# Two heads to a tile of 32 output rows in linear attention: narrower gather, spread and projection, column sums in two column tiles, new orders

**Profiler page.** One profiled execution on the slowest core, in us unless ns is written; L12 is line 12 of the kernel. 1 busy time (PEld: TensorE's weight loads), 2 busy tenths in 40 slices (PEclk: granted clock), 3 DMA queues, 4 the chain that ended last, 5 costly groups with the idle time before them and its releaser, 6 DMA issues.

```text
span 832.1 us, 18813 instructions
## 1 busy us (share of the span) xinstructions
PE 708.4 (85%) x7751; PEld 318.6 (38%) x7751; DVE 635.7 (76%) x1079; ACT 532.2 (64%) x930; POOL 330.6 (40%) x287
## 2 busy tenths in 40 slices
PE   4665689799989999898989898989989898988773
PEld 2322334244444444443434443444434333433321
DVE  5777869698988888888988888898768895645330
ACT  2334376769686877868686858686766848484630
POOL 4454552325263545354453525263433434121000
PEclk9878899899999999999999999999989999999975
DMA  3223211102021111202030312120110100000001
GB/s 71 55 52 83 47 46 34 33 11 54 19 49 32 45 36 29 52 20 61 8 72 3 69 30 51 31 51 11 44 37 2 34 10 16 15 2 10 7 5 23
DMA packets 78562, 28.30 MB, mean 34 GB/s; under 512 B 70276, under 2 KB 78468, under 8 KB 78468
## 3 DMA queue, kind: packets, MB, share of 16 engines
q1 hardware_dynamic: 75268, 26.43, 14.0%
q10 hardware_dynamic: 3200, 0.58, 0.4%
HBM read 13.28 MB, written 3.05 MB: 20 GB/s over the span
## 4 chain that ended last, share of the span: by engine, by line
PE 57%; DVE 15%; ACT 8%; SPq 7%; DMA 4%; issue 4%; POOL 3%; POOLq 0%; DVEq 0%; ACTq 0%
PE ring L970 16%; PE ring L1038 5%; SPq L554 4%; PE ring L1125 4%; PE ring L1097 4%; PE ring L1026 3%; PE ring L1002 3%; PE ring L1106 3%; PE ring L1062 2%; PE ring L943 2%; PE ring L1088 2%; ACT pm L834 2%; ACT hid L869 2%; PE ring L1054 2%; PE ring L977 1%
## 5 line engine op out<-in xcount | busy, mean ns | idle before, releaser
L834 ACT ACTIVATE pm<-ring,two_col 93x744 f32<-93x744 f32 x128 | 105.2, 871 | 12.8 <-PE ring L1026 11.9
L1402 DVE TENSOR_TENSOR hidw<-hid,ring 128x744 f32<-128x744 f32 x48 | 44.5, 928 | 43.3 <-PE ring L1088 32.4
L690 POOL TENSOR_TENSOR h_in<-base_D,carry_D 128x372 f32<-128x372 f32 x16 | 15.6, 977 | 138.3 <-DVE base_D L1288 112.2
L1038 PE MATMUL ring<-pm,v 97*32 97x93 f32 x2048 | 55.6, 251 | 11.9 <-ACT pm L834 9.0
L770 ACT ACTIVATE soft_A<-ring,bdt_col 128x744 f32<-128x744 f32 x16 | 14.1, 880 | 80.6 <-PE ring L970 80.6
L869 ACT ACTIVATE hid<-ring,b_col 128x372 f32<-128x372 f32 x96 | 49.3, 566 | 23.5 <-PE ring L1106 23.3
L1026 PE MATMUL ring<-q_exp,qk 32*93 32x372 f32 x512 | 57.6, 520 | 7.8 <-POOL q_exp L708 2.6
L1106 PE MATMUL ring<-nrm_f,w 64*64 64x372 f32 x384 | 41.6, 505 | 22.1 <-DVE quad_D L1272 13.0
L686 POOL TENSOR_TENSOR du_C<-delta_C,x_C 128x744 f32<-128x744 f32 x16 | 29.5, 1841 | 75.8 <-ACT delta_C L782 55.6
L693 POOL TENSOR_TENSOR base_C<-base_C,carry_C 128x744 f32<-128x744 f32 x16 | 40.1, 2507 | 48.2 <-DVE base_C L1288 27.0
L1038 PEld LDWEIGHTS ring<-pm,v 97*32 97x32 f32 x2048 | 42.3, 112 | 41.0 <-ACT pm L834 21.7
(11 more groups left out here) (277 smaller groups left out, 1862.2 us busy)
## 6 DMA issues: line engine op xcount, KB each, us to landing
xin_A<-in_x_dram SPq DMA_DIRECT2D x62, 93.0 KB
xin_B<-in_x_dram SPq DMA_DIRECT2D x62, 93.0 KB
x_A<-x_A SPq DMA_DIRECT2D x32, 93.0 KB, 2.2
x_B<-x_B SPq DMA_DIRECT2D x32, 93.0 KB, 2.6
x_C<-x_C SPq DMA_DIRECT2D x32, 93.0 KB, 2.2
out_dram<-osb SPq DMA_DIRECT2D x16, 186.0 KB
x_D<-x_D SPq DMA_DIRECT2D x32, 46.5 KB, 2.0
w<-in_L_ffn_expert_w_dram SPq DMA_DIRECT2D x10, 48.0 KB
```

The costliest lines, as they stand in the source:

```text
L834: a.activation(pm[q % 2][h][0:TOUT].rearrange("m a j n -> m a (j n)"), out_of(f"att.s{q}{h}")[0:TOUT, :, 0:COLS], ACT.Square, bias=two_col ...
L1038: ins = mm(o[32 * j:32 * j + 32, 0, at:at + TOUT], v1[:, q, H * h + 4 * b + j, :], pm[q % 2][h][:, b, j, :], start=True, stop=True, tile_p ...
L1402: tt(hidw[k][:], hid2[:], out_of(f"ffn.g_{k}")[:, :, 0:COLS], ALU.mult).then_inc(me, 1)
```

**Starting point.**

- time, median of 3 runs: 836.59 us (832.17 to 836.82)
- time of the profiled execution: 834.02 us
- its span: 832.1 us
- TensorE matmul busy: 708.4 us, 85%
- VectorE busy: 635.7 us, 76%
- ScalarE busy: 532.2 us, 64%
- GpSimd busy: 330.6 us, 40%
- mean granted clock of TensorE: 0.953 of full

**Computes.**

```python
def _L0_attn_ref(x, Wqkv, bqkv, Wproj, bproj, temperature):
    ...
    v1 = jnp.concatenate([jnp.ones((B, H, N, 1), dtype=v.dtype), v], axis=-1)
    qn = _normalize(q) * (scale * temperature)
    kn = _normalize(k) * scale
    vN = v1 / N
    kv_mod = jnp.einsum('bhni,bhnj,bhne->bhije', kn, kn, vN)
    kv = jnp.einsum('bhnd,bhne->bhde', kn, vN)
    vsum = jnp.sum(vN, axis=-2)[:, :, None, :]
    y = A * jnp.einsum('bhni,bhnj,bhije->bhne', qn, qn, kv_mod) + scale ** 2 * Bc * jnp.einsum('bhnd,bhde->bhne', qn, kv) + scale ** 4 * Cc * vsum
    y_norm, y = (y[..., :1], y[..., 1:])
    y = y / y_norm
    out = jnp.transpose(y, (0, 2, 1, 3)).reshape(B, N, H * D)
    return out @ Wproj.T + bproj
```

**Modification.** Two heads of a sequence (index b) now share a tile of 32 output rows: the second head's slice of `v1` starts nine columns early, so that its values come out nine rows lower, and its matmul accumulates onto the first's in PSUM, where the padding adds zeros. `yT` and `attT` are half as wide; the gather, the spread and the product with the reciprocals go over 186 columns where they went over 372, and the projection is one matmul for each half where it was two. Weights and biases of the values are laid out in the new order of heads. The two column sums go to rows 96 and 64 of one bank where they went to row 96 of two.

ScalarE issues nineteen loads of weights and biases in place of seventeen of SyncE's. The overflow flag is summed and compared among the last group's expert steps, not after the last output, and the last store is split over SyncE's and ScalarE's queues. FIRST, ORDER and LAST of all engines and the banks are new; the diff shows only TensorE's and SyncE's ORDER of them.

```diff
-        norm_rows = sb("norm_rows", [P, 8, 4])
+        norm_rows = sb("norm_rows", [P, 4, 4, 2])
...
-        wp_t = sb("wp_t", [P, 2, E])
+        wp_t = sb("wp_t", [P, E])
...
+        HEAD = HD + 1
         v1 = sb("v1", [KROW + 1, NPAIR, 2 * H, 32])
         pm = [[sb(f"pm{b}{h}", [KROW + 1, 2, 4, TOUT]) for h in range(2)] for b in range(2)]
-        yT = sb("yT", [P, NPAIR, 4 * TOUT])
-        y_rec = sb("y_rec", [P, COLS])
-        attT = sb("attT", [P, NPAIR, 4, TOUT])
+        yT = sb("yT", [P, NPAIR, 2 * TOUT])
+        y_rec = sb("y_rec", [P, 2 * TOUT])
+        attT = sb("attT", [P, NPAIR, 2, TOUT])
...
         ORDER = {
-            "pe": ("att.s2:4 D.z:3 A.c:1 ffn.h1_1:5 att.s1:4 C.b:2 B.z:1 C.z:2 ffn.gT:5 A.xT:0 att.y1:4 ffn.g_0:5 "
-                    "att.s3:4 D.b:3 att.y2:4 ffn.h2_1:5 ffn.h1_2:5 att.y3:4 ffn.g_1:5 B.b:1 ffn.h2_2:5 D.s:3 "
-                    "att.nrow:4 ffn.g_2:5 ffn.oT:6 D.c:3 B.s:1 att.nb1:4 att.nb0:4 ffn.o:5 att.proj:4 A.dpre:0 C.s:2 "
-                    "C.c:2 att.cen:3 ffn.cen:4 att.var:3 ffn.var:4 B.xT:0 B.c:1 att.qk:3 B.dpre:0 att.n2:3 ffn.rh:4 "
-                    "att.v:3 ffn.lg:4 D.dpre:2 att.vs:3 C.dpre:1 A.z:0 A.b:0 ffn.h1_0:4 att.s0:3 A.s:0 ffn.h2_0:4 "
-                    "att.y0:3"),
...
+            "pe": ("ffn.g_2:6 A.dpre:1 C.c:3 att.nb1:5 att.nb0:5 att.cen:4 ffn.o:6 att.var:4 att.proj:5 B.c:2 "
+                    "ffn.cen:5 att.qk:4 C.s:3 ffn.var:5 att.n2:4 B.xT:1 att.v:4 A.z:1 ffn.h1_0:5 B.dpre:1 ffn.rh:5 "
+                    "A.b:1 D.dpre:3 A.s:1 ffn.lg:5 C.dpre:2 B.z:1 att.vs:4 att.s0:4 ffn.h2_0:5 D.z:3 att.y0:4 "
+                    "att.s2:4 A.c:1 ffn.h1_1:5 att.s1:4 D.b:3 C.z:2 ffn.gT:5 att.y1:4 ffn.g_0:5 A.xT:0 ffn.h2_1:5 "
+                    "C.b:2 ffn.h1_2:5 ffn.g_1:5 att.s3:4 B.s:1 ffn.oT:6 att.y2:4 att.y3:4 D.c:3 ffn.h2_2:5 D.s:3 "
+                    "B.b:1 att.nrow:4"),
...
-            "sp": ("A.swap:1 D.swap:3 C.swap:2 A.load:0 B.swap:1 ffn.store:7 B.load:0"),
...
+            "sp": ("D.swap:3 A.load:0 C.swap:2 B.load:0 ffn.store:7 A.swap:0 B.swap:0"),
...
-                 "att.vs": (2, "act att.vrow"), "att.nrow": (1, "act att.nln"), "att.proj": (1, "dve att.mid"),
+                 "att.vs": (1, "act att.vrow"), "att.nrow": (1, "act att.nln"), "att.proj": (1, "dve att.mid"),
...
+        MAIN["pe"].insert(MAIN["pe"].index(("ffn.h2_2", NG - 1)), ("prep.flag", NG - 1))
+        MAIN["dve"].insert(MAIN["dve"].index(("ffn.hidw2", NG - 1)), ("prep.again", NG - 1))
+        JOBS["prep.flag"] = (1, "dve prep.again")
+        BANK["prep.flag"] = BANK["ffn.rh"]
...
-        NSSM, NQKVP, NLATE, MASKS = 14, 6, 36, 18
+        NSSM, NQKVP, NLATE, MASKS = 14, 6, 38, 22
...
-                load(wp_in[:, k, :, 1:HD + 1], Wproj[:, 4 * HD * k:4 * HD * (k + 1)].rearrange("c (j d) -> c j d", j=4),
+                load(wp_in[:, :, HEAD * k + 1:HEAD * k + HEAD], Wproj[:, 4 * HD * k:4 * HD * (k + 1)].rearrange("c (j d) -> c j d", j=4),
...
-                    if s == "l2":
-                        load(bqk_col[half, :], bqkv[0:P].rearrange("(c e) -> e c", c=2), "late")
-                        load(bv_row[:, k, :], bqkv[P:P + E].rearrange("(a e) -> a e", a=1).broadcast_to([TOUT, E]), "late")
-                        load(bp_col[half, :], bproj.rearrange("(e a) -> e a", a=1), "late")
-                    if s == "l3":
-                        for i in range(2):
-                            load(w1[half, (i ^ k)::2, :], e_w1.rearrange("(c i) d h -> i d c h", i=2)[i], "late")
-                        for b in range(2):
-                            load(b1_col[half, b, :], e_b1.rearrange("(c k) h -> k h c", k=2)[k ^ b], "late")
-                        load(b2_col[half, :], e_b2.rearrange("(c k) h -> k h c", k=2)[k], "late")
...
-                    sp.dma_start(out[bass.ds(g % NG * GB, GB), :, :].rearrange("b t e -> t b e"),
-                                 osb[:]).then_inc(done["sp ffn.store"], 16)
+                    n_out = GB // 2 if g == NG - 1 else GB
+                    sp.dma_start(out[bass.ds(g % NG * GB, n_out), :, :].rearrange("b t e -> t b e"),
+                                 osb[:, 0:n_out]).then_inc(done["sp ffn.store"], 16)
 
             walk(MAIN["sp"], do, lambda: None)
-            assert n == {"ssm": 8, "qkvp": 2, "late": NLATE}
-            sp.wait_ge(done["sp ffn.store"], 16 * NG)
+            assert n == {"ssm": 8, "qkvp": 2, "late": NLATE - 19}
             sp.wait_ge(prep["flag"], 1)
             again = sp.value_load(flag_i[0:1, 0:1], min_val=0, max_val=1)
             with sp.If(again != 0):
+                sp.wait_ge(done["sp ffn.store"], 16 * NG)
+                sp.wait_ge(sem("last_store"), 16)
                 walk(GENERAL["sp"], do, lambda: None)
                 sp.wait_ge(done["sp ffn.store"], 32 * NG)
+            sp.wait_ge(done["sp ffn.store"], 16 * NG)
+            sp.wait_ge(sem("last_store"), 16)
...
-                            pattern=[[0, 8], [-32, 4]], channel_multiplier=1).then_inc(cst, 1)
+                            pattern=[[0, 4], [-32, 4], [-HEAD, 2]], channel_multiplier=1).then_inc(cst, 1)
...
-                g.affine_select(out=norm_back[:], in_=norm_back[:], compare_op=ALU.not_equal, fill=1.0,
-                                base=-32 * q, pattern=[[-1, 4], [0, 32]], channel_multiplier=1).then_inc(cst, 1)
-                pool.wait_ge(cst, 15 + q)
+                for b in range(2):
+                    t_ = norm_back[:, :, HEAD * b:HEAD * b + HEAD]
+                    g.affine_select(out=t_, in_=t_, compare_op=ALU.not_equal, fill=1.0, base=-32 * q - b,
+                                    pattern=[[-2, 4], [0, HEAD]], channel_multiplier=1).then_inc(cst, 1)
+                    pool.wait_ge(cst, 15 + 2 * q + b)
...
-                                           out_of("att.vs")[KROW:KROW + 1, b, 0:4 * H * (HD + 1)].rearrange(
+                                           out_of("att.vs")[KROW - 32 * b:KROW - 32 * b + 1, 0, 0:4 * H * (HD + 1)].rearrange(
...
-                    a.activation(yT[:, q], out_of(f"att.y{q}")[:, 0, 0:COLS], ACT.Copy).then_inc(me, 1)
+                    a.activation(yT[:, q], out_of(f"att.y{q}")[:, 0, 0:2 * TOUT], ACT.Copy).then_inc(me, 1)
...
-                    a.activation(y_rec[:], out_of("att.nrow")[:, 0, 0:COLS], ACT.Ln).then_inc(me, 1)
+                    a.activation(y_rec[:], out_of("att.nrow")[:, 0, 0:2 * TOUT], ACT.Ln).then_inc(me, 1)
...
+                    if g == NG - 1:
+                        act.wait_ge(me, COUNT["act ffn.out", g])
+                        act.dma_start(out[g * GB + GB // 2:(g + 1) * GB, :, :].rearrange("b t e -> t b e"),
+                                      osb[:, GB // 2:GB]).then_inc(sem("last_store"), 16)
+
+            def load(dst, src):
+                act.dma_start(dst, src, allow_slow_non_contiguous=True).then_inc(prep["late"], 16)
+
+            def prepare(g, u, s):
+
+                for k in range(2):
+                    half = slice(E * k, E * k + E)
+                    if s == "l2":
+                        load(bqk_col[half, :], bqkv[0:P].rearrange("(c e) -> e c", c=2))
+                        for b in range(2):
+                            load(bv_row[:, k].rearrange("t (j b d) -> t j b d", j=4, b=2)[:, :, b, :],
+                                 bqkv[P + 32 * b:P + 32 * b + 32].rearrange("(a j d) -> a j d", a=1, j=4).broadcast_to(
+                                     [TOUT, 4, HD]))
+                        load(bp_col[half, :], bproj.rearrange("(e a) -> e a", a=1))
+                    if s == "l3":
+                        for i in range(2):
+                            load(w1[half, (i ^ k)::2, :], e_w1.rearrange("(c i) d h -> i d c h", i=2)[i])
+                    if s == "l5":
+                        for b in range(2):
+                            load(b1_col[half, b, :], e_b1.rearrange("(c k) h -> k h c", k=2)[k ^ b])
+                        load(b2_col[half, :], e_b2.rearrange("(c k) h -> k h c", k=2)[k])
+                if s == "l2":
+                    load(temp_row[:], temperature.rearrange("a (k h) b c -> (a b c) k h", k=1).broadcast_to([P, 2, H]))
...
+                if s == "flag":
+                    need(g, "dve prep.flags")
+                    mm(o[0:1, 0:1], flag_sum[:], blk_mean[:, 0:1], start=True, stop=False, skip_group_check=True)
+                    mm(o[0:1, 0:1], flag_sum[:], blk_mean[:, E:E + 1], start=False, stop=True,
+                       skip_group_check=True).then_inc(me, 1)
...
                     for b in range(2):
-                        ins = mm(o[KROW:KROW + 1, b, 0:4 * H * (HD + 1)], four[:],
+                        r = KROW - 32 * b
+                        ins = mm(o[r:r + 1, 0, 0:4 * H * (HD + 1)], four[:],
                                  v1[0:TOUT, 2 * b:2 * b + 2, :, 0:HD + 1].rearrange("m q h d -> m (q h) d"),
-                                 start=True, stop=True, tile_position=(0, KROW))
```

(93 more changed lines are left out.)

**Estimate beforehand.** The prediction took TensorE to set the pace between 180 and 660 us. From 836.6 us it took 30 for TensorE's work, 6 for the ramp and 1 for the end: 799.6, forecast as 799 us, range 782 to 816.

**After the run.** Faster: a run takes 6.5% less time than it did.

| | before | after |
|---|---|---|
| time, median of 4 runs | 836.71 us | 780.95 us (775.98 to 784.14) |
| ratio, 95% interval | | 0.9347 [0.929, 0.9403] |
| time of the profiled execution | 834.02 us | 784.14 us |
| its span | 832.1 us | 782.4 us |
| TensorE busy | 708.4 us | 681.5 us |

The profile after is of the slowest of the four executions, so the spans of the two profiles differ by 49.7 us where the medians differ by 55.8.

What follows compares the result with a forecast made beforehand.

Steps and rivals of the forecast that it cites:

- the term for the middle: Attention groups after the ramp: TensorE's shorter work, half of its busy time or 35.7 us, taken as 30 us off the end.
- The ramp: Start of the kernel, before 120 us: moving seventeen small loads from SyncE's queue to ScalarE's was to save 6 us.
- The risk that VectorE would become the pace-setter: New order fits waits worse; each of 16 groups waits 3 us more, ending about 848 us; slower by over 1%: 0.03.
- TensorE sets the pace, so its saved time comes off the end: Between 180 and 660 us: TensorE, busy 110.25 of 120 us, bounds; nearly all time taken from its work was to come off.
- The work's own term: Gather, projection, spread and column sums on TensorE: half their busy time, 35.7 us, less weight loads and fixed costs: 30 us.
- VectorE's product with the reciprocals: VectorE's attention work: was to lose some 12 us, half of 28.4 less fixed cost, keeping VectorE behind TensorE.
- ScalarE's copy and reciprocals: ScalarE's attention work: was to halve, keeping ScalarE behind the shorter TensorE; no separate saving in us given.
- the second queue: In the ramp: ScalarE's queue takes seventeen small loads from SyncE's, nineteen there as one is split; 6 us saved.
- the 19.4% of the chain: First 130 us: issue of loads from SyncE's queue, 25 us, mostly loads of x that stay; 6 us taken as saved.
- The tail: After the last output: earlier flag and half of the last store on another queue were to save 1 us.

**Why the size was wrong where the direction was right.**

The forecast was faster by 37 us, to 799 us; the kernel became faster by 55.8 us, to 780.95, just under the lower end of the range, 782. The direction, and TensorE as the busiest engine of the middle, were right. What failed is the term for the middle: it counted TensorE's shorter work alone, at 30 us, and put the effect of the new orders at nothing. The middle (from the first attention group to the last) became 43.9 us shorter, 28.9 us of it busy time and 15.0 us idle time of TensorE. The ramp before it became 7.0 us shorter where 6 were forecast, and that agreement is luck, as told below.

**The main cause: the new orders, and the narrower work that pays in full only under them.** The prediction named the new orders only as a risk, and said that time taken from TensorE's work would nearly all come off the end. With the orders, banks, queues and tail of the change but the attention left in its old, wide layout, the kernel took 802.46 us against 832.15 (0.965; its executions lie between 791.78 and 807.87). With the narrow attention and the old orders it took 832.44 against 832.15 (0.999), and both together give 0.935. Part of that 0.999 is a cost that the new layout's bias loads have in the ramp. With these loads in whole rows the narrow attention takes the old orders from 1 to 0.991 and the new ones from 0.965 to 0.923. In the middle the new orders cut TensorE's idle time from 55.2 to 40.6 us with the wide attention, and it is 40.2 us in the changed kernel. So not only TensorE's load but also the step lists and banks set the period of the groups; no run separates lists from banks. The risk that VectorE would become the pace-setter did not come true: it is busy 516.4 of the 610.3 us of the middle, and TensorE's idle time fell.

**"TensorE sets the pace, so its saved time comes off the end" failed under the old orders.** The column sums alone, moved to two column tiles, took 7.8 us less of TensorE's busy time, but its whole busy time in the middle fell by only 3.9 us, its idle time rose by 2.5 us, and the kernel's time changed by nothing measurable (0.999). The whole narrow attention under the old orders, cleared of the cost of its bias loads, gained 0.9% (0.991). Under the new orders the same narrowing shortened the middle from 635.1 to 610.3 us, 24.8 us for 24.4 us of busy time. A busy share of 110 of 120 us looked like a bound, and TensorE was still waiting at each group for other engines.

**Part of what was saved was given back in the clock.** Busy time times mean granted clock is an estimate of the work at the full 2.4 GHz. In the middle that is 599.0 x 0.99 = 593 us before, 595.6 x 0.95 = 566 us with the narrow attention and whole-row bias in the old orders, and 570.1 x 1.00 = 570 us after. So the old orders did contain less work, and TensorE did it more slowly; its idle time was nearly the same (57.5 us for 55.2). With the bias loaded in pieces of eight values, too, single stretches of 20 us had a granted clock of 0.91 where before had 1.00. The difference is not one of a single execution: over all of the narrow attention's ten executions in the old orders the kernel's mean granted clock was 0.923 to 0.944, and 0.941 to 0.963 in the nineteen of before on the same chip. The new orders held the clock at 0.99 to 1.00 in the middle with either attention. The Trainium skill, "TensorE: Matmul & The Clock Gate", in "What's actually happening", says that "the default state is throttled, and activity releases the throttle". The trace is in line with that, as the clock fell where the same order carried less work, but it does not prove it. Nor does a run tell whether the other engines held the period, and the clock fell because TensorE had less to do in it, or whether the lower clock alone ate the gain. No run held the clock while the work changed, so the clock's share of the loss rests on this estimate.

**The work's own term, 30 us after an allowance, was a little high.** In the same new orders, wide against narrow, the projection went from 23.5 to 14.3 us of busy time, the spread back from 19.5 to 15.3, the column sums from 19.1 to 11.1 and the gather from 13.3 to 8.7: 26.0 us together. None halved, and the spread, whose matmuls went from 523 to 382 ns for half the columns, did least. VectorE's product with the reciprocals lost 12.2 us, as forecast. ScalarE's copy and reciprocals, which were to halve too, went only from 46.3 to 31.3 us, and the prediction cited rows that do not show them.

**The ramp was two large terms and not one of 6 us.** To the first attention group it went from 108.6 to 101.6 us. With the attention wide, the new start needs 91.6 us, 17.0 us less. The narrow layout gave 10.0 back, which the prediction didn't see: it counted the split of the value bias only as two more loads, nineteen for seventeen. With the bias in whole rows and two copies on VectorE the kernel takes 769.76 us (ratio 0.923 against 0.935), and the first attention group starts at 93.1 us. ScalarE's queue had held ScalarE itself: its step behind the loads stood for 17.41 us, and for 4.40 us with whole rows. The bias loads took 2.55 and 4.46 us a pair to issue, and the loads of 64 values behind them 5.40 and 4.35. With all nineteen loads put back on SyncE's queue the changed kernel took 789.65 us, ratio 0.947 against 0.935, so the second queue is worth about 10 us where the prediction had 6. The prediction also misread its source: the 19.4% of the chain in the first 130 us were loads of x alone. The loads of weights and biases were another row, 5.2%, and all of it lies before 15 us, ahead of the loads that moved. So no row carried the 6 us.

**The tail, 1 us predicted, stays unsettled.** From the last attention group to the end it was 69.3 us before and 63.3 us in the new orders with either the wide attention or the whole-row bias, but 70.5 us in the changed kernel's profile, which was its slowest execution, with a granted clock of 0.63 there instead of 0.74 to 0.82. No run took the new flag or the split store away alone.

**What to carry to other kernels.**

In a kernel whose engines walk fixed step lists, a busy share of 92% does not show that saved work comes off the end: compare the waits inside one period first, and expect to re-make the orders with the work. Cut the execution at a step that repeats in each group, and compare ramp, middle and tail separately: here 9 to 10 us lost in the ramp hid behind a gain in the middle. When a layout changes, look at the piece size of every load that follows it, and let an engine reorder a small tile on chip.

**What the runs showed of the hardware that was not expected.**

- The cost of a load in many small pieces falls in good part on the instruction behind it. After two loads of 372 pieces of 32 bytes each, which took 1.79 to 4.46 us to issue together, a load of 64 values took 3.83 to 5.40 us, against 0.48 to 0.60 us behind loads of whole rows.
- Such loads on ScalarE's queue hold back its computing: one step stood for 17.41 us behind them, and for 4.40 us with the loads in whole rows.
- With less work in the same order TensorE's granted clock in the middle was lower, 0.97 and 0.95 for 0.99, at nearly the same idle time (59.1 and 57.5 us for 55.2).
- Two matmuls of one output row each overlap more when they are in column tiles 96 and 64 of one PSUM bank than when both are in column tile 96, in two banks: 64 matmuls of 411 ns took 10.7 us of busy time instead of 18.5.
